# Rounding the expert weights to the matmul type on VectorE instead of ScalarE, in a four-layer mixture-of-experts kernel

## The edit

ScalarE's copies that round raw weights to their high parts (two of 1024 columns for W1 and two for W2, per expert) are gone. VectorE makes them instead, as one `tensor_copy` of 2048 columns for W1 and one for W2. For the next expert the W1 copy stands behind hidden tile 2 (behind tile 4 in the last expert), the W2 copy behind hidden tile 6; for the first expert they stand just ahead of the low parts, and the ninth W2 is copied after the last scaling. The semaphores count one copy per expert instead of two. ScalarE's last small activation of block one, run so that its function table is in place, writes a tile of its own instead of the bias tile.

```diff
--- before.py
+++ after.py
@@ -719,22 +719,8 @@
                 act.wait_ge(x_turned, e + 1)
                 act.activation(xs[0][:, :, :], x_ps[:, :, 0:slots], ACT.Copy).then_inc(x_hi, 1)
 
-            def w1_high(e, c):
-                act.wait_ge(w1_in[e % 2], 16 * (e // 2 + 1))
-                act.activation(w1s[e % 2][0][:, c, :], w1_raw[e % 2][:, c, :], ACT.Copy).then_inc(w1_hi, 1)
-
-            def w2_high(e, c):
-                half = slice(c * FC // 2, (c + 1) * FC // 2)
-                act.wait_ge(w2_in[e % 2], 16 * (e // 2 + 1))
-                act.activation(w2s[e % 2][0][:, half, :], w2_raw[e % 2][:, half, :], ACT.Copy).then_inc(w2_hi, 1)
-
-            w1_high(0, 0)
-            w1_high(0, 1)
             rows_hi(0)
-            w2_high(0, 0)
-            w2_high(0, 1)
             for e in range(E8):
-                more = e + 1 < E_ALL
                 for f in range(FC):
                     n = e * FC + f
                     act.wait_ge(up_done, n + 1)
@@ -743,24 +729,28 @@
                         act.wait_ge(h_ready, n - HB + 1)
                     act.activation(hf[:, f % HB, :], h_ps[:, f % HB, 0:slots], func,
                                    bias=b1T[:, n:n + 1]).then_inc(act_done, 1)
-                    if f in (1, 2) and more:
-                        w1_high(e + 1, f - 1)
-                    if f in (4, 5) and more:
-                        w2_high(e + 1, f - 4)
                 if e + 1 < E8:
                     rows_hi(e + 1)
-            following.prepare(act, st, b1T[:, 0:1])
+            following.prepare(act, st)
 
         @block.vector
         def _(dve):
+            def w1_high(e):
+                dve.wait_ge(w1_in[e % 2], 16 * (e // 2 + 1))
+                dve.tensor_copy(w1s[e % 2][0][:, :, :], w1_raw[e % 2]).then_inc(w1_hi, 1)
+
             def w1_low(e, c):
-                dve.wait_ge(w1_hi, 2 * e + c + 1)
+                dve.wait_ge(w1_hi, e + 1)
                 dve.tensor_tensor(w1s[e % 2][1][:, c, :], w1_raw[e % 2][:, c, :], w1s[e % 2][0][:, c, :].bitcast(F32),
                                   ALU.subtract).then_inc(w1_split, 1)
 
+            def w2_high(e):
+                dve.wait_ge(w2_in[e % 2], 16 * (e // 2 + 1))
+                dve.tensor_copy(w2s[e % 2][0][:, :, :], w2_raw[e % 2]).then_inc(w2_hi, 1)
+
             def w2_low(e, c):
                 half = slice(c * FC // 2, (c + 1) * FC // 2)
-                dve.wait_ge(w2_hi, 2 * e + c + 1)
+                dve.wait_ge(w2_hi, e + 1)
                 dve.tensor_tensor(w2s[e % 2][1][:, half, :], w2_raw[e % 2][:, half, :], w2s[e % 2][0][:, half, :].bitcast(F32),
                                   ALU.subtract).then_inc(w2_split, 1)
 
@@ -786,9 +776,11 @@
             dve.wait_ge(b2_lo, 1)
             dve.wait_ge(ones_set, 1)
             dve.tensor_copy(b2_pair[0:1, :], b2_high[0:1, :].bitcast(F32)).then_inc(b2_ready, 1)
+            w1_high(0)
             w1_low(0, 0)
             w1_low(0, 1)
             rows_lo(0)
+            w2_high(0)
             w2_low(0, 0)
             w2_low(0, 1)
             for e in range(E8):
@@ -800,16 +792,21 @@
                     if f == 0 and e >= 1:
                         scale(e - 1)
                     late = 2 if e + 1 == E8 else 0
+                    if f == 2 + late and more:
+                        w1_high(e + 1)
                     if f == 3 + late and more:
                         w1_low(e + 1, 0)
                     if f == 4 + late and more:
                         w1_low(e + 1, 1)
+                    if f == 6 and e + 1 < E8:
+                        w2_high(e + 1)
                 if e + 1 < E8:
                     rows_lo(e + 1)
                     w2_low(e + 1, 0)
                     w2_low(e + 1, 1)
             scale(E8 - 1)
             if E_ALL > E8:
+                w2_high(E8)
                 dve.wait_ge(y_out, 16 * E8 * J)
                 w2_low(E8, 0)
                 w2_low(E8, 1)
@@ -1152,14 +1149,14 @@
         self.from_memory = (gate_w, gate_b, time_w, time_b, eb1, eb2, sb1, sb2)
         self.gw, self.tw = sb("gw", [P, 4, KC, E4]), sb("tw", [P, KC, 2 * E4])
         self.gb, self.tb = sb("gb", [1, 2 * E4]), sb("tb", [1, 2 * E4])
-        self.act_cond = sb("act_cond", [P, KC, B])
+        self.act_cond, self.warm = sb("act_cond", [P, KC, B]), sb("warm", [P, 16])
         self.tw_in, self.gate_in, self.b_in = (sem.of_pool_dma("c1_" + x) for x in "tw_in gate_in b_in".split())
 
     experts = 1
 
-    def prepare(self, act, st, spare):
+    def prepare(self, act, st):
         act.activation(self.act_cond[:, :, :], st.condT[:, :, :], ACT.Silu)
-        act.activation(spare, st.ones[:, 0:1], ACT.Gelu_apprx_tanh)
+        act.activation(self.warm[:, 0:1], st.ones[:, 0:1], ACT.Gelu_apprx_tanh)
 
     def load(self, sp, st, w1_split, w2_split):
         gate_w, gate_b, time_w, time_b, eb1, eb2, sb1, sb2 = self.from_memory
```

## The computation

```python
def _L0_ffn_ref(x, router_w, router_b, w1, b1, w2, b2):      # capacity 320 rows per expert
    ...
    buf = buf[:, :capacity]
    h = jax.nn.gelu(jnp.einsum('ecd,edh->ech', buf, w1) + b1[:, None, :], approximate=False)
    out = jnp.einsum('ech,ehd->ecd', h, w2) + b2[:, None, :]
    ...
    y = jnp.einsum('ned,ne->nd', gathered, weights)
    return y.reshape(B, T, D)

def _L2_ffn_ref(x, Wr, W1, b1, W2, b2):                      # k = 512 rows per expert
    ...
    X_in = xt[idx]
    h = jax.nn.gelu(jnp.einsum('ekd,edh->ekh', X_in, W1) + b1[:, None, :], approximate=False)
    X_e = jnp.einsum('ekh,ehd->ekd', h, W2) + b2[:, None, :]
    contrib = (G[..., None] * X_e).reshape(E * k, D)
    out = jnp.zeros((N, D), dtype=x.dtype).at[idx.reshape(-1)].add(contrib)
    return out.reshape(B, S, D)

x = x + _L0_ffn_ref(_L0_cond_ref(x, cond_1024, ...), ...)
x = x + _L1_ffn_ref(_L1_cond_ref(x, cond_1024, ...), ...)
x = x + _L2_ffn_ref(_L2_cond_ref(x, cond_1024, ...), ...)
x = x + _L3_ffn_ref(_L3_cond_ref(x, cond_1024[:, None, :], ...), ...)
```

## Baseline

| | |
|---|---|
| time, median of 3 runs | 2324.4 us (2315.03 to 2325.63) |
| the profiled execution's own time | 2325.63 us |
| its span | 2323.9 us |
| mean granted TensorE clock | 0.916 |
| TensorE busy | 2040.3 us (88%) |
| TensorE weight loads busy | 1637.2 us (70%) |
| VectorE busy | 1306.3 us (56%) |
| ScalarE busy | 1034.9 us (45%) |
| GpSimd busy | 286.6 us (12%) |
| expert loop of block one | about 105 to 250 us |
| expert loop of block two | about 1519 to 1715 us |

### Its profile

The page is one execution under the profiler, slowest core; times in us unless marked ns, Lnnn a source line. Parts: engine busy times, 40 slices in busy tenths (PEclk is TensorE's granted clock), DMA queues, the critical chain, the costliest instruction groups (busy, mean ns, idle before and its releaser), DMA issues. The chain is left out here.

```text
span 2323.9 us, 33845 instructions
## 1 busy us (share of the span) xinstructions
PE 2040.3 (88%) x13199; PEld 1637.2 (70%) x13199; DVE 1306.3 (56%) x2414; ACT 1034.9 (45%) x2007; POOL 286.6 (12%) x308
## 2 busy tenths in 40 slices
PE   5799799999899999999999896489966867698698
PEld 3499688888687888888888784378953655466465
DVE  2665456877775465464463313554547347365796
ACT  2366455564444454454454322155633236454332
POOL 1343101332100000000000002144520000000000
PEclk7799899999999999999999997689987766899899
DMA  2654213223015213112100100544561002010000
GB/s 83 222 161 122 48 39 107 91 91 110 1 44 115 34 40 61 34 40 62 34 15 10 38 36 8 169 141 122 133 156 47 2 1 56 19 57 1 0 10 28
DMA packets 111162, 150.46 MB, mean 65 GB/s; under 512 B 6857, under 2 KB 93432, under 8 KB 110617
## 3 DMA queue, kind: packets, MB, share of 16 engines
q1 hardware_dynamic: 99836, 130.14, 19.1%
q0 software_dynamic: 11168, 18.18, 4.0%
HBM read 124.08 MB, written 24.22 MB: 64 GB/s over the span
## 5 line engine op out<-in xcount | busy, mean ns | idle before, releaser
L1813 DVE TENSOR_TENSOR m_h_lo<-m_hf,m_h_hi 128x512 fp32r<-128x512 f32 x256 | 173.8, 691 | 311.8 <-ACT m_hf L1788 308.0
L1785 ACT ACTIVATE m_h_hi<-m_h_ps,m_bT 128x512 fp32r<-128x512 f32 x256 | 177.0, 691 | 368.2 <-PE m_h_ps L396 348.6
L1788 ACT ACTIVATE m_hf<-m_h_ps,m_bT 128x512 f32<-128x512 f32 x256 | 175.0, 684 | 0.0
L799 DVE TENSOR_TENSOR e_h_lo<-e_hf,e_h_hi 128x320 fp32r<-128x320 f32 (+1 forms) x128 | 75.4, 589 | 143.7 <-ACT e_hf L744 141.4
L1466 DVE TENSOR_TENSOR c_h_lo<-c_hf,c_h_hi 128x512 fp32r<-128x512 f32 x120 | 92.1, 775 | 88.2 <-ACT c_hf L1416 87.4
L741 ACT ACTIVATE e_h_hi<-e_h_ps,e_b1T 128x320 fp32r<-128x320 f32 (+1 forms) x128 | 81.2, 635 | 117.0 <-PE e_h_ps L396 115.8
L642 POOL DMA_INDIRECT token_sums<-e_y,slot_row x56 | 98.8, 1764 | 184.3 <-DVE e_y L778 173.7
L1413 ACT ACTIVATE c_h_hi<-c_h_ps,c_b 128x512 fp32r<-128x512 f32 x88 | 62.6, 711 | 106.4 <-PE c_h_ps L396 105.8
L1272 POOL TENSOR_TENSOR cT<-cT,c_yg 128x128 f32 x88 | 76.8, 873 | 267.9 <-DVE c_yg L1484 254.2
L396 PE MATMUL m_y_ps<-m_h_hi,l_w_1hi 128*128 128x512 f32 x256 | 100.7, 394 | 3.4 <-issue 3.4
L396 PE MATMUL m_h_ps<-m_x_hi,l_w_0hi 128*128 128x512 f32 x256 | 100.5, 392 | 0.7 <-DVE m_x_lo L1807 0.7
(11 more groups left out here) (698 smaller groups left out, 5502.4 us busy)
## 6 DMA issues: line engine op xcount, KB each, us to landing
cT<-in_L_ffn_W_dram SPq DMA_DIRECT2D x30, 1024.0 KB, 5.4
res<-in_L_cond_ew_dram SPq DMA_DIRECT2D x22, 1024.0 KB, 5.1
cT<-in_L_ffn_w_dram SPq DMA_DIRECT2D x16, 1024.0 KB, 5.7
res<-gates_rows SPq DMA_DIRECT2D x8, 1024.0 KB, 15.2
token_rows<-d_tok SPq DMA_DIRECT2D x2, 2112.0 KB, 10.4
token_sums<-res SPq DMA_DIRECT2D x2, 2048.0 KB, 7.6
res<-token_sums SPq DMA_DIRECT2D x8, 512.0 KB, 5.5
cT<-modulation_rows SPq DMA_DIRECT2D x8, 512.0 KB, 5.9
```

Of the source, the lines that this page charges most:

```text
L799: dve.tensor_tensor(hs[1][:, f, :], hf[:, f % HB, :], hs[0][:, f, :].bitcast(F32), ALU.subtract).then_inc(h_ready, 1)
L1785: act.activation(hs[0][:, f, :], h_ps[:, f % HB, :], ACT.Relu, bias=bT[:, at:at + 1])
L1788: act.activation(hf[:, f % HB, :], h_ps[:, f % HB, :], ACT.Relu, bias=bT[:, at:at + 1]).then_inc(act_done, 1)
L1813: dve.tensor_tensor(hs[1][:, f, :], hf[:, f % HB, :], hs[0][:, f, :].bitcast(F32), ALU.subtract).then_inc(h_ready, 1)
```

## Expected

TensorE was taken to set the pace in both expert blocks, with VectorE some 55% busy. Terms of +0.5, 0, -1.4 at most and up to +1 us were summed to between -1 and +1 us: 2324 us, range 2314 to 2331.

## On the chip

The edit cost 0.89% of the run time.

The changed kernel takes 2343.33 us (median of 6 runs, 2340.02 to 2346.65); the kernel before takes 2324.99 us in the runs beside it (2315.03 to 2327.61). The ratio is 1.0089 with a 95% interval of 1.0067 to 1.0111: the kernel is 0.9% slower. The profiled execution's span is 2338.2 us.

What follows compares the result with a forecast made beforehand.

Steps and rivals of the forecast that it cites:

- the copies cost 1.21 us each, and VectorE has room: Both expert blocks: VectorE gains 34 copies at 1.21 us, 41 us, 2.4 us per expert, against 4.06 us idle per expert.
- the relief of ScalarE: Copies of 73 us leave ScalarE; TensorE's waits for its stored activations in the first block go, -1.4 us at most.
- both copies fit, and next to nothing reaches TensorE: First block's expert of 17.44 us: VectorE idles 4.06 us, with 1.29 us holes at the W1 copy, so TensorE hardly notices.
- the strongest case against me: VectorE copy far slower on 128 partitions, or holding back GpSimd's gathers and scatters: 16 experts at 1 us each, 2340 us.
- slower 0.06: Whole kernel: chance 0.06 of being slower, beside 0.89 for within 0.5% and 0.05 for faster by over 0.5%.
- The term for the start of block one: W1 copy stands between 101.19 us and the rows' low part at 104.20, which moves to 104.74: +0.5 us.
- the start of block two: The same sum with the W1 copy ends at 1517.60 us, before the 1517.91 of before: 0.
- +1 at most: End of block one: the shared expert's copy falls into VectorE's 4.07 us wait, may slow GpSimd's last scatter: up to +1 us.

Runs made afterwards that it cites:

- run 443: Not a follow-up run but a count: in the kernel before, TensorE had run 443 matmuls in layer 1's window from 900 to 1000 us; 439 after the change.

## Review

### Why the prediction was wrong

I predicted no difference, 2324 us in a range up to 2331 us; the kernel measured 2343.33 us, 0.9% slower.

**What caused the measured time.** Two effects, and both hang on the tile of 64 bytes per partition that the change gave to ScalarE's last small activation. First, 12.5 us in block one, for which it takes VectorE's copies as well: GpSimd's indirect DMAs were shut out for up to 9 us at a time until an unbroken run of VectorE ended, and two gathers that had queued behind such scatters fell into the next run, so that TensorE waited 6.66 and 6.59 us and then ran at a granted clock of 0.50. Second, 7.8 us in layer 1: the tile lies ahead of the other tiles of block one and of layer 1 and moved them by 64 bytes, and with that TensorE ran 439 matmuls in a window of 100 us where it had run 443, at clock 1.00 in both. The changed kernel without the tile took 2316.14 us, 0.25% faster than before (ratio 0.9975, 0.9958 to 0.9991), and with the tile placed where it moves nothing 2317.42 us (0.9979). The kernel before with the tile alone took 2328.90 us (1.0034), with layer 1 7.4 us longer and block one 3.7 us shorter.

**Right: the copies cost 1.21 us each, and VectorE has room.** All 34 took 1.21 to 1.22 us on 128 partitions, as the copy of 2048 elements from which I took the price (that one ran on one partition, not on two as I wrote). With the copies moved behind the low part of the next expert's rows, the experts lasted 16.69 us, shorter than any of before.

**Right, but too small: the relief of ScalarE.** I gave it 1.4 us at most, the waits that the trace put down to it. It was worth 0.47 us per expert of block one (17.43 to 16.96 us without the tile), 3.8 us for eight; with the same copies on VectorE and ScalarE keeping its own, an expert still lasted 17.43 us. These are an expert of the kernel before and then one of the changed kernel without the tile (stretch, its length, busy time of TensorE's matmuls and weight loads, VectorE, ScalarE and GpSimd with counts, granted clock, DMA):

```profile
143.64:161.08 17.44, 17.24 (x132) 16.54 (x131) 10.20 (x16) 11.23 (x22) 8.22 (x6) 1.00 0.62 162
```

```profile
161.03:177.99 16.96, 16.96 (x132) 16.53 (x131) 12.02 (x18) 7.69 (x18) 15.13 (x7) 1.00 0.60 164
```

TensorE was idle 0.20 us of the first, the wait that I had counted, and not at all in the second. The other 0.28 us are time in which both traces call it busy, for the same 132 matmuls; why they went faster isn't shown.

**Wrong: "both copies fit, and next to nothing reaches TensorE".** I added up VectorE's busy time against its idle time and looked only at VectorE's next deadline. Its idle time had another user. GpSimd, at 12% busy no limiting engine, depended on VectorE's gaps for its indirect DMAs. The gaps of 1.29 us between hidden tiles, which I counted as free room for the copies, were among them. I had named GpSimd in the strongest case against me, at up to 1 us per expert and 2340 us in all, and gave slower 0.06. That the time came out near those 2340 us is luck, as I had taken the price from the wrong quantity: not 1 us on each of 16 experts, but two late gathers in one block, with the rest in layer 1, which I hadn't named; and a blocked scatter doesn't take the copy's 1.2 us longer but lasts until VectorE's run ends, 8 to 9 us.

It doesn't take a copy. With each copy replaced by a two-operand maximum, which takes 2.28 us, the stalls grew to 11.27 us and the kernel took 2358.38 us. With the copies added to the kernel before, whose ScalarE still made VectorE wait 0.60 and 0.84 us between hidden tiles, no scatter was over 2.71 us and the kernel took 2319.97 us against 2320.12. The stalls needed both halves of the change: more work on VectorE, and the ScalarE waits gone that had broken it up.

The page "SBUF — State Buffer" of the Trainium skill, in its section on who interferes with whom, says that VectorE and GpSimd share a pair of SBUF ports under an exclusive lock, and that a VectorE operation with two SBUF inputs contends with a GpSimd instruction that reads SBUF; the gathers and scatters here read their row numbers from `slot_row` in SBUF. The stalls agree with that: each of the gathers and scatters that took over 6 us ended 0.78 to 0.98 us (gathers) or 1.39 to 1.57 us (scatters) after VectorE's run ended or came to an operation that reads PSUM. The DMAs that passed do not: with the copies added to the kernel before, a scatter took 1.71 us, from 168.00 us on, while VectorE ran subtractions with two SBUF inputs without a gap from 167.76 to 171.32 us. The same section infers that `tensor_tensor` leaves the descriptor generation of GpSimd's DMAs alone. Here it didn't: with the maximum in place of each copy, a gather took 10.23 us beside a run of `tensor_tensor` operations alone, and the measurement decides.

**Missed: the tile.** I read the tile as a change of destination and gave it no term. It had two: +7.8 us in layer 1, and 0.27 us less per expert of block one, with either engine making the copies (17.44 to 17.16 us, and 16.96 to 16.69). The second turned into a loss. From the end of a stalled scatter, GpSimd's queue needs 7.62 us to come to the next expert's third gather. VectorE's next unbroken run begins 8.04 us after that end when an expert lasts 16.96 us, and 7.77 us after it at 16.69 us. A gather before took 0.2 us longer, and the third one came 0.06 us too late and was stuck for 8.14 us, twice. That the gathers are the way is shown: with them issued ahead of the scatters, in the changed kernel with its tile, long stalls remained, but every expert lasted 16.69 or 16.70 us and block one 167.3 us instead of 186.4. That the 0.27 us decide whether the gather is caught is read from the traces; no run varied them by themselves.

**What stays open.** Not every unbroken run of VectorE stalls GpSimd: with the copies moved, and with the copies added to the kernel before, scatters of 1.85 and 1.71 us passed in the middle of one. VectorE trailed ScalarE by less there, but what exactly lets GpSimd in I can't say. Nor do I know why a move by 64 bytes changes the spacing of matmuls, up in one stage and down in another; other widths weren't tried, but for the placement at the end, which moves nothing. Nor is the place all of it: with the gathers ahead of the scatters and the tile where the change has it, TensorE ran 430 matmuls in the same 100 us.

**The sum.** Block one +12.5 us and layer 1 +7.8 us make 20.3 us; the medians differ by 18.3 us. The 12.5 us are 1.5 us at the start (34.5 us instead of 33.0 from dispatch to the first low part of the second expert), 14.0 us in the next six experts (9.76 and 8.72 us for the two late gathers, less 0.74 us in each of six for the shorter time), and -3.1 us from there to layer 1. The term for the start of block one was too small as well: I gave it +0.5 us, and TensorE's first product with an expert's weights came 13.22 us behind the last row of dispatch instead of 11.88, 1.3 us later. To the start of block two I gave 0, and in this pair of traces it took 14.80 us instead of 13.42; the other traces scatter more there. The terms that I listed, +0.5, -1.4 at most and +1 at most, give -0.9 to +1.5 us and not -1 to +1; this has no part in the miss.

### What to carry to other kernels

Before work goes to VectorE, ask who lives in its gaps: GpSimd's stalled indirect DMAs got through only when VectorE paused or read PSUM, so a run without a gap matters more than a busy share. Place such work so that it doesn't close the last gap of a run (here, behind the operation that reads PSUM, which took block one from 186.4 to 166.4 us), and have GpSimd issue what TensorE needs, the gathers, ahead of what nobody waits for. Place a new small tile where it moves no other, and test it by itself: 64 bytes per partition were worth 27 us here (2343.33 against 2316.14 us).

### What the runs showed of the hardware

- An indirect DMA on GpSimd, 0.9 to 1.6 us alone, took 6.1 to 11.3 us when it was caught in a run of VectorE without a gap on operands in SBUF. It ended at a near fixed time after the run ended or came to an operation that reads PSUM: 0.78 to 0.98 us for a gather, 1.39 to 1.57 us for a scatter. Not every such run caught one: scatters of 1.71 and 1.85 us passed in two of the kernels. VectorE's own operations kept their 0.48 and 1.21 us.
- Moving tiles by 64 bytes in SBUF changed the pace of a TensorE that was busy all the time at granted clock 1.00: 438 or 439 matmuls of 512 columns in 100 us instead of 443 in layer 1, and an expert of 320 rows in 17.16 us instead of 17.44.
- A 6.66 us wait of TensorE cost 9.76 us: the granted clock was 0.50 (1.2 GHz) from 170.90 to 181.20 us and 1.00 again after.
